# Attention's prologue and unit order rebuilt, and a fourth of combine's pick sums on GpSimd

### What is the reference?

```python
x = x + layernorm(attention(layernorm(x)))      # 16 heads of 8
#   scores = Q K^T / sqrt(8) + lambda * (tanh(Q) J) tanh(K)^T
#   out = softmax(scores) V, then @ Wo.T + bo
x = x + layernorm(experts(layernorm(x)))        # 8 picks of 64 experts
#   shared_out + sum over the 8 picks of (weight * expert result)
...                                             # state-space and switch blocks
```

### What was edited?

In attention: X is loaded in four chunks with a semaphore each; seven of the weight and vector loads are issued by ScalarE. VectorE computes the statistics of a chunk ahead of applying the one before it. TensorE turns chunks 0 and 1, and turns chunks 2 and 3 inside the projection of chunks 0 and 1, through the banks `pst` and `ps1[1]`. GpSimd waits for VectorE's first split before it begins its own; its selector copies (`selects`), splits and `v_of` come in another order, and TensorE waits for the selectors of each unit rather than for all six. In the loop, ScalarE evacuates after the second exponential (it was the fourth), and copies the turned maxima after the fourth (it was the third); TensorE turns the maxima behind `pv` and one head later. VectorE's two casts of `split_max` become `max` of a tile with itself. The statistics and residuals of three chunks move into the last units. In combine, GpSimd adds the eight picks of the last tile of each chunk in three additions, and computes the roots itself in between.

```diff
-        wide = [flat(x) for x in (ps1[0], ps1[1], ps2[0], ps2[1])]
+        pst_flat = pst[:].rearrange("p a b c -> p (a b c)")
+        turned = [pst_flat, flat(ps1[1]), pst_flat, pst_flat]
         qbank, kbank = [flat(x) for x in ps2], [flat(x) for x in pso]
...
         def _(sp):
-            sp.dma_start(X[:], io["x"].rearrange("b (t p) e -> p (b t) e", p=P)).then_inc(x_ready, 16)
-            for n, name in enumerate(("WqT", "WkT", "WvT", "WoT", "Jd")):
-                sp.dma_start(w[:, n, :], io[name]).then_inc(loaded, 16)
-            for n, name in enumerate(("bq", "bk")):
-                sp.dma_start(vec[:, n:n + 1], io[name].unsqueeze(1)).then_inc(loaded, 16)
-            sp.dma_start(vec[:, 2:3], io["lam"].unsqueeze(1).to_broadcast([P, 1])).then_inc(loaded, 16)
+            by_tile = io["x"].rearrange("b (t p) e -> p (b t) e", p=P)
+            for c in range(NCH):
+                at = slice(c * TPC, (c + 1) * TPC)
+                sp.dma_start(X[:, at], by_tile[:, at]).then_inc(x_in[c], 16)
+                if c == 0:
+                    sp.dma_start(ident[:], io["ident"]).then_inc(loaded, 16)
             for n, name in enumerate(("bv", "bo")):
                 sp.dma_start(rowb[:, n, :], io[name].unsqueeze(0).to_broadcast([P, E])).then_inc(loaded, 16)
-            sp.dma_start(ident[:], io["ident"]).then_inc(loaded, 16)
             sp.dma_start(selF[KROWS:KALL], io["sel"]).then_inc(loaded, 16)
+            sp.dma_start(vec[:, 2:3], io["lam"].unsqueeze(1).to_broadcast([P, 1])).then_inc(loaded, 16)
             sp.wait_ge(zero_ready, 1)
...
             pool.memset(V[:, :, :, D:D + 1], 1.0).then_inc(v_ones, 1)
+            step.then(pool.memset(Vb[:], 0.0))
             norms.roots(pool, step, 0)
-            pool.wait_ge(norms.rstd_ready, NCH)
-            step.then(pool.memset(Vb[:], 0.0))
...
+            pool.wait_ge(loaded, 16 * NLOAD)
+            pool.wait_ge(norms.rstd_ready, NCH)
             pool.wait_ge(qj_ready, 1)
+            pool.wait_ge(first_split, 1)
             split_first(pool, step, 1)
...
             pool.wait_ge(split_ready, 1)
-            pool.wait_ge(loaded, 16 * NLOAD)
-            selects(0)
-            selects(1)
             pool.wait_ge(v_ready, 1)
...
             pool.wait_ge(v_ready, NCH)
-            for b in range(2, AHEAD):
-                split_first(pool, step, b)
-                split_rest(pool, step, b).then_inc(split_ready, 1)
-                pool.wait_ge(split_ready, b)
+            split_first(pool, step, 2)
+            split_rest(pool, step, 2).then_inc(split_ready, 1)
+            pool.wait_ge(split_ready, 2)
+            selects(0)
             spread_max(0)
-            for q in range(2, SLOTS):
-                selects(q)
+            selects(1)
+            split_first(pool, step, 3)
+            split_rest(pool, step, 3).then_inc(split_ready, 1)
+            pool.wait_ge(split_ready, 3)
             for b in range(NB):
                 more = b + AHEAD < NB
-                if b > 1:
-                    v_of(b)
                 spread_max(2 * b + 1)
+                if b == 0:
+                    selects(2)
+                    selects(3)
+                if b == 1:
+                    selects(5)
                 if more:
...
                     spread_max(2 * b + 2)
+                if b == 0:
+                    selects(4)
+                if 1 < b + 1 < NB:
+                    v_of(b + 1)
                 if more:
...
-            for c in range(NCH):
+            for n, name in enumerate(("WqT", "WkT", "WvT")):
+                act.dma_start(w[:, n, :], io[name]).then_inc(loaded, 16)
+            for n, name in enumerate(("bq", "bk")):
+                act.dma_start(vec[:, n:n + 1], io[name].unsqueeze(1)).then_inc(loaded, 16)
+            act.dma_start(w[:, 4, :], io["Jd"]).then_inc(loaded, 16)
+            act.dma_start(w[:, 3, :], io["WoT"]).then_inc(loaded, 16)
+            step = Steps(act, act_step)
+            def turned_in(c):
                 act.wait_ge(hT_psum, c + 1)
-                act.activation(hT[:, c * CH:(c + 1) * CH], wide[c], ACT.Copy).then_inc(hT_ready, 1)
+                act.activation(hT[:, c * CH:(c + 1) * CH], turned[c], ACT.Copy).then_inc(hT_ready, 1)
+            turned_in(0)
+            turned_in(1)
             act.wait_ge(loaded, 16 * NLOAD)
-            step = Steps(act, act_step)
             step(act.activation(identB[:], ident[:], ACT.Copy))
...
+                if c + 2 < NCH:
+                    turned_in(c + 2)
                 act.wait_ge(qj_psum, c + 1)
...
                         act.activation(PT[:, h], ps2[h % 2][:], ACT.Exp).then_inc(exp_ready, 1)
-                        if h == 2 and u + 1 < UNITS:
+                        if h == 1 and not first:
+                            evacuate(u - 1, 1 - hh)
+                        if h == 3 and u + 1 < UNITS:
                             copy_max(u + 1, 1 - hh)
-                        if h == 3 and not first:
-                            evacuate(u - 1, 1 - hh)
                         if h == 7 and hh == 0 and b:
...
             step = Steps(dve, dve_step)
-            dve.wait_ge(x_ready, 16)
-            norms.rows(dve, step, 0, X, Hn, normed)
+            def measured(c):
+                dve.wait_ge(x_in[c], 16)
+                norms.statistics(dve, step, 0, c, X)
+            def applied(c):
+                norms.apply(dve, 0, c, X, Hn).then_inc(normed, 1)
+            measured(0)
+            measured(1)
+            applied(0)
+            measured(2)
+            applied(1)
+            measured(3)
+            applied(2)
+            applied(3)
             dve.wait_ge(loaded, 16 * NLOAD)
...
                 src, part_ = mx[:, hh], mp[hh]
-                step.then(dve.tensor_copy(part_[:, :, 0], src))
+                step.then(dve.tensor_tensor(part_[:, :, 0], src, src, ALU.max))
                 step.then(dve.tensor_tensor(mr[:], src, part_[:, :, 0], ALU.subtract))
-                step.then(dve.tensor_copy(part_[:, :, 1], mr[:]))
+                step.then(dve.tensor_tensor(part_[:, :, 1], mr[:], mr[:], ALU.max))
                 dve.tensor_tensor(part_[:, :, 2], mr[:], part_[:, :, 1], ALU.subtract).then_inc(parts_ready, 1)
...
                         split_max(u + 1, 1 - hh)
+                    if u + 2 == UNITS:
+                        dve.wait_ge(y_ready, NB - 2)
+                        for c in range(NCH - 1):
+                            norms.statistics(dve, step, 1, c, Y)
                     for h in range(HU):
...
                             normalise(u - 1, 1 - hh)
+                    if u + 2 == UNITS:
+                        for c in range(NCH - 1):
+                            norms.residual(dve, step, 1, c, Y, X, x_done)
...
                 one(b)
-            dve.wait_ge(y_ready, NB - 1)
-            for c in range(NCH - 1):
-                norms.statistics(dve, step, 1, c, Y)
             normalise(UNITS - 1, 1)
-            norms.residual(dve, step, 1, 0, Y, X, x_done)
-            norms.residual(dve, step, 1, 1, Y, X, x_done)
             project(NB - 1)
-            norms.residual(dve, step, 1, 2, Y, X, x_done)
...
             pe.wait_ge(loaded, 16 * NLOAD)
-            for c in range(NCH):
+            def turn(c):
                 pe.wait_ge(normed, c + 1)
+                if c > 1:
+                    pe.wait_ge(hT_ready, (c, c - 1)[c == 2])
                 for j in range(TPC):
-                    t = pe.transpose(wide[c][:, j * P:(j + 1) * P], Hn[:, c * TPC + j, :], ident[:])
+                    t = pe.transpose(turned[c][:, j * P:(j + 1) * P], Hn[:, c * TPC + j, :], ident[:])
                 t.then_inc(hT_psum, 1)
+            turn(0)
+            turn(1)
             for c in range(NCH):
                 at = slice(c * CH, (c + 1) * CH)
-                pe.wait_ge(hT_ready, NCH if c == 0 else c + 1)
+                pe.wait_ge(hT_ready, c + 1)
                 if c >= 2:
...
                     pe.wait_ge(v_ready, c - 1)
...
                 for j in range(TPC):
...
                 v.then_inc(v_psum, 1)
+                if c + 2 < NCH:
+                    turn(c + 2)
                 pe.wait_ge(qk_ready, 2 * c + 1)
...
                     pe.wait_ge(max_rows, u + 1)
+                    pe.wait_ge(k_ready, min(u + 1, SLOTS))
                 for jt in range(TPB):
...
                 by_rows(1, h)
-            pe.wait_ge(k_ready, SLOTS)
             def one(b):
...
                             by_rows(u + 2, h)
-                        if h == 1 and u + 1 < UNITS:
+                        if h == 1 and u > 0:
+                            pv(u - 1, 1 - hh, s if hh else 1 - s, 1)
+                        if h == 2 and u + 1 < UNITS:
...
                             max_transposed(u + 1, 1 - hh)
-                        if h == 1 and u > 0:
-                            pv(u - 1, 1 - hh, s if hh else 1 - s, 1)
                         if h == 4 and hh == 1 and b > 0:
...
```

(46 more changed lines are left out.)

### What did one profiled run look like?

The page is one execution under the profiler, slowest core; times in us unless marked ns, Lnnn a source line. Parts: engine busy times, 40 slices in busy tenths (PEclk is TensorE's granted clock), DMA queues, the critical chain, the costliest instruction groups (busy, mean ns, idle before and its releaser), DMA issues. The chain is left out here.

```text
span 1027.3 us, 12275 instructions
## 1 busy us (share of the span) xinstructions
PE 774.9 (75%) x4172; PEld 498.9 (49%) x4172; DVE 635.0 (62%) x1189; ACT 350.0 (34%) x615; POOL 559.4 (54%) x469
## 2 busy tenths in 40 slices
PE   4658888736718988889918297699999997499993
PEld 2224454423218988778918132123232323347992
DVE  4577777489962322222317767999999995742335
ACT  2426666613302332223300138444444440022323
POOL 3966632141335777757531500799999981441334
PEclk9769999968967999999968598599999999589998
DMA  2585779033014676667508133245333500355832
GB/s 61 123 184 111 153 139 358 2 151 99 0 32 130 252 248 219 181 215 247 215 24 320 34 83 71 41 109 105 104 103 102 102 11 0 118 218 185 305 114 82
DMA packets 67153, 137.44 MB, mean 134 GB/s; under 512 B 13015, under 2 KB 38781, under 8 KB 64916
## 3 DMA queue, kind: packets, MB, share of 16 engines
q1 hardware_dynamic: 57892, 123.45, 40.3%
q0 software_dynamic: 7616, 13.21, 4.9%
q10 hardware_dynamic: 1584, 0.01, 0.1%
HBM read 111.23 MB, written 27.83 MB: 135 GB/s over the span
## 5 line engine op out<-in xcount | busy, mean ns | idle before, releaser
L1468 POOL TENSOR_TENSOR m_dbu<-m_du,m_bs 128x1024 f32<-128x1024 f32 x64 | 148.8, 2355 | 2.6 <-DVE m_h L1652 2.6
L1812 PE MATMUL m_acc<-m_hc,identity 128*128 128x512 f32 x256 | 127.8, 624 | 25.1 <-DVE m_hc L1663 25.0
L1652 DVE TENSOR_TENSOR_SCAN m_h<-m_da,m_dbu 128x1024 f32<-128x1024 f32 x64 | 144.3, 2274 | 0.4 <-ACT m_da L1542 0.4
L1085 DVE TENSOR_TENSOR e_a<-e_px,e_silu 128x480 f32<-128x480 f32 x64 | 42.1, 658 | 148.4 <-ACT e_silu L1050 148.4
L1542 ACT ACTIVATE m_da<-m_delta,m_nega 128x510 f32<-128x510 f32 x128 | 83.0, 681 | 109.7 <-DVE m_h L1652 109.7
L451 DVE TENSOR_REDUCE a_mx<-a_s 128x2 f32<-128x512 f32 x128 | 83.8, 688 | 43.8 <-PE a_s L551 42.8
L1025 POOL DMA_INDIRECT pick_results<-e_out,row_table x80 | 79.5, 993 | 45.1 <-DVE e_out L1092 22.3
L1015 POOL DMA_INDIRECT e_g<-expert_rows,row_table x80 | 77.0, 962 | 39.8 <-issue 23.5
L414 ACT ACTIVATE a_pt<-a_s 128x512 f32<-128x512 f32 x128 | 74.2, 599 | 63.8 <-PE a_s L563 62.4
L1812 PEld LDWEIGHTS m_acc<-m_hc,identity 128*128 128x128 f32 x256 | 44.3, 191 | 105.4 <-DVE m_hc L1663 57.6
L1050 ACT ACTIVATE e_silu<-e_px 128x480 f32<-128x480 f32 x64 | 36.6, 571 | 141.1 <-PE e_px L1139 141.1
(11 more groups left out here) (333 smaller groups left out, 1424.9 us busy)
## 6 DMA issues: line engine op xcount, KB each, us to landing
w<-in_w1T_dram SPq DMA_DIRECT2D x16, 1536.0 KB, 6.9
s_w<-in_wts_dram SPq DMA_DIRECT2D x22, 768.0 KB, 4.6
m_bs<-state_inputs SPq DMA_DIRECT2D x16, 1024.0 KB, 8.2
w<-in_w2T_dram SPq DMA_DIRECT2D x16, 768.0 KB, 8.7
pick_results<-a_zero SPq DMA_DIRECT2D x16, 512.0 KB, 7.5
c_z<-pick_results SPq DMA_DIRECT2D x16, 512.0 KB, 10.4
a_bounce<-a_part SPq DMA_DIRECT2D x8, 768.0 KB, 4.9
m_cs<-state_inputs SPq DMA_DIRECT2D x16, 256.0 KB, 3.2
```

The costliest lines, as they stand in the source:

```text
L1468: pool.tensor_tensor(dBu[m % SRING][:], du[:, :, c * CH:(c + 1) * CH], row, ALU.mult).then_inc(dBu_ready, 1)
L1652: v.tensor_tensor_scan(hst[m % SRING][:].rearrange("p h t -> p (h t)"), dA[m % 2][:].rearrange("p h b t -> p (h b t)"), dBu[m % SRING][:]. ...
L1812: x = pe.matmul(acc[h][:], ident[:], hC[m % HRING][:, h, :], start=False, stop=(n == DS - 1))
```

### How long did it take before?

| what | us |
|---|---|
| median of 3 runs | 1026.0 (1020.9 to 1028.25) |
| profiled execution, its time | 1030.1 |
| profiled execution, its span | 1027.3 |
| PE / PEld busy | 774.9 / 498.9 |
| DVE / ACT / POOL busy | 635.0 / 350.0 / 559.4 |
| attention, first instruction to last residual | 0.3 to 219.2 |
| of it, the loop's first columns (L563) | from 65.3 |
| combine, first load issued to last residual | 537.4 to about 574.7 |
| two residuals of VectorE (L96, L111) ahead of the last projection's addition (L479) | 209.1 to 212.6 |

### What happened to the run time?

Change in run time: -2.8%.

The changed kernel takes 992.8 us (median of 10 runs, 989.6 to 1015.1) against 1025.0 us for the kernel before, measured again beside it. The ratio is 0.9715, 95% interval 0.9674 to 0.9756: faster, by 32.2 us between the medians. The ratio is taken over the undisturbed (fast) runs alone, where it stands for about 29 us, with an interval of 25 to 33.

A forecast was written before the change was run, and what follows sets the result against it. The prediction took the core to work through stages in series where the change acts, so stage savings come off the total: 14 + 11 + 3 + 4.5 = 32.5 us, from 1026 to 993.5 us, between 984 and 1004.

The forecast's parts named there:

- the start of attention: Attention before its loop over units: earlier projection, cheaper first split and small casts, no selector wait; 14 us in all.
- The earlier projection: Start of attention: X in four chunks, weights on a second queue, first chunk turned alone; projection some 8 us sooner.
- a transposition put in between: Start of attention: a transposition put into the earlier projection gives back 1 to 2 us of its gain.
- GpSimd's order ahead of the loop: Before the loop: VectorE's first split no longer shares its time with GpSimd's; together with cheap small casts, 4 us.
- The wait of 5.2 us for the selector casts: Before the loop: the first exponential-side scores' 5.2 us wait for six selector casts on GpSimd goes.
- GpSimd would take some of that back: Before the loop: GpSimd, with the third and fourth splits between its casts, takes back some of 5.2 us; no size given.
- The cheap form of the small casts: Before the loop: small casts of the maxima, 1.98 us for one, become cheap; 4 us together with the first split.
- The loop: Attention's loop over units: new places attack TensorE waits of 8.8, 6.0 and 4.9 us, 19.7 us; 11 us counted.
- The end of attention: After the loop: residuals of three chunks no longer stand ahead of the last projection; 3 us.
- Combine: Combine stage: one of each chunk's two 1.9 us VectorE reductions goes to GpSimd; 4.5 us of 7.6.

### Why the prediction's total was right and three of its terms were not

The forecast was 993.5 us, 32.5 us off, as 14 + 11 + 3 + 4.5 for the start of attention, its loop over units, its end and combine. The measured time is 992.8 us, 32.2 us off. In the traces the four terms are 20.0 + 6.2 + 3.3 + 2.7. The main cause of the gain is the start of attention: the loop's first columns (its score matmuls with the maxima subtracted) run at 45.3 us instead of 65.3. Three terms missed, and their errors of +6.0, -4.8 and -1.8 us nearly cancelled. That the total came within 1 us is luck, and more exact than the measurement, whose interval runs from 25 to 33 us off.

- **The earlier projection** was forecast at 8 us, with 1 to 2 us given back to a transposition put in between. It came 7.9 us sooner, at 11.5 us, and on balance nothing was given back. The turn of a later chunk does stand in between, for 0.4 us, but from the start of the projection to the scaling of the first chunk's QJ it took 5.6 us where it had taken 6.7, since the chunk's later matmuls were faster: the eight of V took 1.05 us for 1.91, though the granted clock is 1.00 in both stretches. With loads and turning alone put back, the first columns came 7.3 us later and the kernel took 998.1 us.
- **GpSimd's order ahead of the loop** was the under-sized term. VectorE's first split takes 3.9 us alone and took 7.2 us beside GpSimd's; from the first operation of the split of the maxima to TensorE's turning of its parts it is 0.86 us for 3.28. The two had been forecast at 4 us together and gave 5.7. The wait of 5.2 us for the selector casts is gone as well. The step that failed was that GpSimd would take some of that back ahead of the loop: it didn't, for four casts and a split were put off into the loop instead. With that order alone put back, the first columns came 11.9 us later and attention ended 8.5 us later.
- **The cheap form of the small casts** was a wrong mechanism. `max` of a tile with itself is held by GpSimd just as a cast is: with the casts put back the durations agreed within 14 ns and the kernel took 990.4 us. Ahead of the loop the small operations became fast because GpSimd was idle there, by its order and by nothing in their form.
- **The loop** was forecast 11 us shorter, of 19.7 us in which TensorE waited for evacuated sums, for the parts of the maxima and for the copy of V, and came 6.2 us shorter. The new places of evacuation, of the turning of the maxima and of the copy of V are worth 12.3 us together: with them alone put back the loop took 145.6 us for 133.3. What each is worth wasn't measured. The missing step was that GpSimd's instructions hold VectorE, which sets the pace of a unit once those three waits are gone. The small operations that split the maxima were held for 10.8 us in the changed kernel's loop and for 1.5 us in the loop before. Of the 10.8 us, 6.0 lie in the first four units, where GpSimd's postponed work stands among its splits, and 4.8 lie beside later splits that both kernels have. The postponed work is only part of the cause: with GpSimd's order alone put back the loop took 129.9 us, 3.4 us less, and the operations were still held for 10.2 us. By the times at which the maxima are turned, the step from the first unit to the second grew from 8.0 to 10.2 us, the next seven took 8.8 us each for 9.0, and only the last six, where GpSimd has no splits left, fell from 8.8 to 7.6. Written as reductions, which aren't held, and with the two remainders left out, the same four operations made the loop 10.2 us shorter, for a kernel of 979.5 us.
- **The end of attention**, 3 us forecast for residuals taken away from in front of the last projection, measured 3.3.
- **Combine** was forecast at 4.5 us of the 7.6 of four reductions and came to 2.7 in the traces, of which only 0.9 is due to GpSimd's sums: VectorE's chain from its first addition on takes 24.0 us for 24.9. The first chunk's reduction was hidden anyway, as forecast; of the other three, 5.7 us, a wait for GpSimd's sum took back 1.25, and normalisations and additions to X beside GpSimd's took back 0.99, 1.77 and 0.54. That VectorE would be held was the omission, the same as in the loop. The other 1.8 us of the 2.7 lay in waiting for the first chunk, and with combine alone put back they did not return. That kernel's time, 996.6 us, doesn't tell 0.9 from 4.5; the trace does.

The Trainium skill, in "SBUF — State Buffer", section "SBUF: two separate sides", describes a pair of ports that VectorE and GpSimd share under an exclusive lock for a whole instruction, taken by VectorE's two-port modes and also by operations with two inputs in SBUF while GpSimd reads SBUF. By that rule a cast in such a mode and a max of a tile with itself are held alike, and this case's traces agree: 1.82 and 1.81 us at most, for 0.17 when GpSimd is idle. Its section "Who interferes with whom" says that tensor_reduce never contends on trn2; the traces agree, with 64 such operations of 16 elements a partition between 169 and 171 ns, many of them begun while GpSimd ran a split or a cast.

What stays open: the kernel with GpSimd's order ahead of the loop put back took 1008.7 us and so lost 7 to 9 us more than its attention stage explains, in routing and experts, whose code was not touched.

### What carries over to other kernels?

Before moving work to GpSimd or to a later time on it, look at which VectorE operations will run beside it: in these traces casts, scalar operations and two-input operations waited for the end of its running instruction, even with 16 elements a partition (up to 1.8 us for 0.17), while reductions didn't. Count that against the gain wherever VectorE sets the pace. A wait that is removed ahead of a loop may reappear inside it as such holding; undoing one part at a time shows it where the totals hide it.

### What did the runs show of the hardware?

- A tensor_tensor with the same SBUF tile as both inputs took up to 1.81 us beside a GpSimd instruction and 0.17 us alone, like a cast of the same size (1.82 and 0.17); a tensor_reduce over an axis of one element does the same copy in 0.17 us beside GpSimd's instructions too.
- The holding goes both ways: in splits run side by side, VectorE's subtraction of 128x1024 took 1.94 us for 1.22 alone, and GpSimd's 2.99 for 2.12.
- Four normalisations of 128x128 took 2.07 and 2.85 us beside GpSimd's additions and 1.08 us otherwise.
